# Eight routed experts in tiles of 128 slots, with repeated weights not fetched again

**Trace summary.** How to read it: one execution, slowest core, us unless ns; L and a number is a source line. 1 busy time by engine, 2 the same in 40 slices (tenths; PEclk the granted TensorE clock), 3 DMA queues, 4 the chain that set the end, 5 groups by cost and what they waited for, 6 DMA issues and landing times. The chain is left out here.

```text
span 2856.5 us, 37030 instructions
## 1 busy us (share of the span) xinstructions
PE 2186.4 (77%) x13287; PEld 1446.1 (51%) x13287; DVE 1705.5 (60%) x4427; ACT 942.9 (33%) x1706; POOL 819.8 (29%) x776
## 2 busy tenths in 40 slices
PE   6887689967798684685678777678887877768796
PEld 3544468844553533363345343456666766535332
DVE  3753310036853768544485576768888887536586
ACT  0142312220052051232204465334444544335343
POOL 1001110024001005552100000777777777403000
PEclk8999679988998795897899897889988998889898
DMA  8210135527213416464500202622222222120000
GB/s 228 66 25 2 57 132 184 184 70 183 81 28 88 129 29 242 170 212 173 109 10 21 83 1 80 142 59 62 64 58 56 67 64 59 49 87 1 0 0 30
DMA packets 130841, 241.60 MB, mean 85 GB/s; under 512 B 39279, under 2 KB 78063, under 8 KB 126327
## 3 DMA queue, kind: packets, MB, share of 16 engines
q1 hardware_dynamic: 71423, 130.36, 15.8%
q0 software_dynamic: 51952, 100.65, 11.9%
q10 hardware_dynamic: 7296, 8.40, 1.0%
HBM read 251.10 MB, written 70.65 MB: 113 GB/s over the span
## 5 line engine op out<-in xcount | busy, mean ns | idle before, releaser
L2996 POOL DMA_INDIRECT L2f_G<-in_L2f_table,L2f_idx x512 | 531.4, 1038 | 176.2 <-issue 153.9
L3347 DVE CUSTOM_DVE_ANT_0 L2f_junk<-L2f_G,L2f_X 128x256 bf16<-128x256 f32 x512 | 182.9, 420 | 134.1 <-DMA L2f_G<-in_L2f_table,L2f_idx 133.8
L3071 PE MATMUL psum<-L2f_G,L2f_diag 128*128 128x256 f32 x768 | 187.8, 397 | 0.0
L3071 PEld LDWEIGHTS psum<-L2f_G,L2f_diag 128*128 128x128 f32 x768 | 151.4, 200 | 33.9 <-issue 8.8
L1192 PE MATMUL psum<-constb 128*128 128x256 bf16 x512 | 91.8, 285 | 74.1 <-PEq L994 39.3
L3048 PE MATMUL psum<-xT,L2f_mw 128*128 128x256 f32 x512 | 133.4, 408 | 10.3 <-DVE L2f_h L3353 10.3
L3211 ACT ACTIVATE L2f_diag<-const,L2f_actd 128x128 f32<-128x128 f32 x400 | 123.9, 388 | 30.1 <-DVE L2f_actd L3361 30.1
L2346 POOL DMA_INDIRECT picks_x<-L1f_rows,L1f_put x64 | 71.2, 1112 | 204.4 <-DVE L1f_sm L2559 185.2
L3048 PEld LDWEIGHTS psum<-xT,L2f_mw 128*128 128x128 f32 x512 | 105.9, 209 | 29.8 <-DVE L2f_h L3353 12.3
L1688 PE MATMUL psum<-L0f_xeT,L0f_we 128*128 128x256 f32 x480 | 107.7, 383 | 0.9 <-DVE L0f_xeT L1723 0.9
L3204 ACT ACTIVATE L2f_actd<-L2f_dots 128x9 f32<-128x9 f32 (+1 forms) x64 | 13.4, 210 | 284.3 <-DVE L2f_dots L3347 284.3
(11 more groups left out here) (668 smaller groups left out, 5043.9 us busy)
## 6 DMA issues: line engine op xcount, KB each, us to landing
L1f_we<-in_L1f_w SPq DMA_DIRECT2D x32, 384.0 KB, 10.4
picks_x<-zeros SPq DMA_DIRECT2D x16, 544.0 KB, 7.9
L1f_xe<-picks_x SPq DMA_DIRECT2D x32, 272.0 KB, 2.9
picks_y<-zeros SPq DMA_DIRECT2D x16, 512.0 KB, 6.6
L2f_G<-in_L2f_table,L2f_idx POOLq DMA_INDIRECT x512, 2.8
slots_x<-zeros POOLq DMA_DIRECT2D x8, 512.0 KB, 7.8
L1f_wb<-in_L2x_w SPq DMA_DIRECT2D x1, 4096.0 KB, 12.2
L1f_g<-picks_y SPq DMA_DIRECT2D x8, 512.0 KB, 12.7
```

The source lines that it names most:

```text
L2996: nc.gpsimd.indirect_dma_start(out=G[:, h, k, :], out_offset=None, in_=ins["L2f_table"], in_offset=bass.IndirectOffsetOnAxis(ap=IDX[:, t, ...
L3071: mm = nc.tensor.matmul(ps[:, MIX + t % 2, 0:D], diag[:, i % 2, k, :], row[:, D:2 * D], start=(h == 0 and k == 0), stop=(h == HEADS - 1 an ...
L3347: e = VE.tensor_tensor_reduce(out=junk[:, k, :], in0=row[:, 0:D], in1=X[:, t % 3, :], scale=1.0, scalar=0.0, op0=ALU.mult, op1=ALU.add, ac ...
```

**Starting point.**

- time, median of 3 runs: 2859.0 us (2856.73 to 2870.11)
- the profiled execution: its time, its span: 2858.27 us, 2856.5 us
- TensorE, VectorE, ScalarE, GpSimd busy, share of the span: 77%, 60%, 33%, 29%
- first layer, L1688: 480 passes, 128 partitions x 256: busy 107.7 us
- second layer, L1701: 480 passes, 128 partitions x 256: busy 106.1 us
- Gelu, L1715: 120: busy 50.4 us, 471 ns each
- weight gathers, L1476: 15: 955 ns each on GpSimd
- first of the first-layer passes to the end of the last copy of a result: 382.5 to 598.4 us
- TensorE busy from 390 to 570 us, granted clock there: 180.0 of 180 us, 1.00

**Computes.**

```python
expert_idx = jnp.argmax(router_probs, axis=-1)
expert_w = jnp.take_along_axis(router_probs, expert_idx[:, None], axis=1)[:, 0]
out = jnp.zeros_like(x_flat)
for e in range(NUM_EXPERTS):                                   # 8
    h = jax.nn.gelu(x_flat @ w1[e] + b1[e], approximate=False) # 256 -> 1024
    y = h @ w2[e] + b2[e]                                      # 1024 -> 256
    sel = expert_idx == e
    out = out + jnp.where(sel, expert_w, 0.0)[:, None] * y
```

**Modification.** A tile has 128 slots, and there are 2048/128 + 7 = 23 of them. The weight table is cut in two, first layer with bias, and second layer, with a gather and a buffer pair for each; the first layer's buffer is refilled as soon as the first layer of the tile two before has been through Gelu. Where a tile has the same expert as the tile two before, its row numbers are set past the end of the table, and the gather, which now checks bounds, moves nothing.

```diff
-    TILE = 256
-    TQ = TILE // P
+    TILE = P
     TILES = T // TILE + E - 1
-        we = sb("we", [P, 2, WROW])
-        def gather_weights(t):
-            nc.gpsimd.indirect_dma_start(out=we[:, t % 2, :], out_offset=None, in_=ins["L0f_w"],
-                                         in_offset=bass.IndirectOffsetOnAxis(ap=weight_row[:, t:t + 1], axis=0))\
-                .then_inc(s[got[t % 2]].sem, 16)
+        wu, wd = sb("wu", [P, 2, DH * F + FT]), sb("wd", [P, 2, FT * D])
+        def gather_up(t):
+            nc.gpsimd.indirect_dma_start(out=wu[:, t % 2, :], out_offset=None, in_=ins["L0f_up"],
+                                         in_offset=bass.IndirectOffsetOnAxis(ap=weight_row[:, t:t + 1], axis=0),
+                                         bounds_check=E * P - 1, oob_is_err=False).then_inc(s[got[t % 2]].sem, 16)
+        def gather_down(t):
+            nc.gpsimd.indirect_dma_start(out=wd[:, t % 2, :], out_offset=None, in_=ins["L0f_down"],
+                                         in_offset=bass.IndirectOffsetOnAxis(ap=weight_row[:, t:t + 1], axis=0),
+                                         bounds_check=E * P - 1, oob_is_err=False).then_inc(s[got_down[t % 2]].sem, 16)
...
-                    gather_weights(0)
+                    gather_up(0)
+                    gather_down(0)
                     for t in range(NT):
                         pool.wait_ge(s["row_ready"].sem, s["row_ready"].at(t + 1))
                         nc.gpsimd.indirect_dma_start(
                             out=c.slots_x[:, :], out_offset=bass.IndirectOffsetOnAxis(ap=slot[:, t:t + 1], axis=0),
                             in_=rows[:, t, :], in_offset=None).then_inc(s["put"].sem, 16)
-                    gather_weights(1)
+                    gather_up(1)
+                    gather_down(1)
...
-                    V.tensor_copy(weight_row[:, :], owner[:, :]).then_inc(s["routed"].sem, 1)
+                    V.memset(held[:, 0:2], 0.0)
+                    link(V.tensor_tensor(held[:, 2:TILES], owner[:, 2:TILES], owner[:, 0:TILES - 2], ALU.is_equal))
+                    V.scalar_tensor_tensor(weight_row[:, :], held[:, :], float(E * P), owner[:, :], ALU.mult, ALU.add)\
+                        .then_inc(s["routed"].sem, 1)
...
                     for t in range(2, TILES):
+                        pool.wait_ge(s["hidden"].sem, s["hidden"].at(FT * (t - 1)))
+                        gather_up(t)
                         pool.wait_ge(s["down_pe"].sem, s["down_pe"].at(t - 1))
-                        gather_weights(t)
+                        gather_down(t)
...
                                 mm = nc.tensor.matmul(ps[:, f // 2, (f % 2) * TILE:(f % 2 + 1) * TILE],
-                                                      we[:, k, j * F + f * P:j * F + f * P + P], xeT[:, k, j, :],
+                                                      wu[:, k, j * F + f * P:j * F + f * P + P], xeT[:, k, j, :],
                                                       start=(j == 0), stop=(j == DH - 1))
...
-                        for q in range(TQ):
-                            for f in range(FT):
-                                if q == 0:
-                                    pe.wait_ge(s["hidden"].sem, s["hidden"].at(FT * k + f + 1, n, 2 * FT))
-                                mm = nc.tensor.matmul(ps[:, 6 + k, q * D:(q + 1) * D], h[:, k, f, q * P:(q + 1) * P],
-                                                      we[:, k, W2 + f * D:W2 + (f + 1) * D], start=(f == 0), stop=(f == FT - 1))
+                        pe.wait_ge(s[got_down[k]].sem, s[got_down[k]].at(16, n, 16))
+                        for f in range(FT):
+                            pe.wait_ge(s["hidden"].sem, s["hidden"].at(FT * k + f + 1, n, 2 * FT))
+                            mm = nc.tensor.matmul(ps[:, 6 + k, 0:D], h[:, k, f, :], wd[:, k, f * D:(f + 1) * D],
+                                                  start=(f == 0), stop=(f == FT - 1))
```

More of the change, by code:

```diff
@@ L72 @@
                    ("bq", 2), ("bk", 2), ("bv", 256), ("bo", 2), ("bow", 256)),
-    "L0f": columns(("gate", 2 * 8), ("rank", 8), ("b2", 256), ("tile", 16), ("lane", 1)),
+    "L0f": columns(("gate", 2 * 8), ("rank", 8), ("b2", 256), ("tile", 24), ("lane", 1)),
     "L3a": columns(("in", 2 * 512), ("out", 2 * 256), ("bin", 4), ("bout", 2), ("conv", 6), ("cb", 2), ("la", 2),
@@ L1460, in moe_top1_stage @@
     NT = T // P
-    TILE = 256
-    TQ = TILE // P
+    TILE = P
     TILES = T // TILE + E - 1
-    WROW = DH * F + FT * D + FT
-    got = ("got_even", "got_odd")
+    B1 = DH * F
+    got, got_down = ("got_even", "got_odd"), ("got_head0", "got_head1")
     with ExitStack() as ctx:
@@ L1488, in moe_top1_stage @@
             passed = sb("passed", [P, TILES, E], F32, part)
-            owner = sb("owner", [P, TILES], F32, part)
+            owner, held = sb("owner", [P, TILES], F32, part), sb("held", [P, TILES], F32, part)
             gt = sb("gt", [E, T], F32, part)
@@ L1618, in moe_top1_stage @@
         with ExitStack() as part:
-            xe = sb("xe", [P, 2, TQ, D], F32, part)
+            xe = sb("xe", [P, 2, D], F32, part)
             xeT = sb("xeT", [P, 2, DH, TILE], F32, part)
             h = sb("h", [P, 2, FT, TILE], F32, part)
-            ye = sb("ye", [P, 2, TQ, D], F32, part)
+            ye = sb("ye", [P, 2, D], F32, part)
             x_in = ("x_even", "x_odd")
             y_out = ("y_even", "y_odd")
-            W2, B1 = DH * F, DH * F + FT * D
             def loop(eng, tile):
@@ L1637, in load @@
                     def load(t, k):
-                        sp.dma_start(xe[:, k, :, :], c.slots_x[bass.ds(t * TILE, TILE), :].rearrange("(q p) d -> p q d", p=P))\
-                            .then_inc(s[x_in[k]].sem, 16)
+                        sp.dma_start(xe[:, k, :], c.slots_x[bass.ds(t * TILE, TILE), :]).then_inc(s[x_in[k]].sem, 16)
                     def store(n, k):
                         sp.wait_ge(s["y_done"].sem, s["y_done"].at(k + 1, n, 2))
-                        sp.dma_start(c.slots_y[bass.ds((2 * n + k) * TILE, TILE), :].rearrange("(q p) d -> p q d", p=P),
-                                     ye[:, k, :, :]).then_inc(s[y_out[k]].sem, 16)
+                        sp.dma_start(c.slots_y[bass.ds((2 * n + k) * TILE, TILE), :], ye[:, k, :]).then_inc(s[y_out[k]].sem, 16)
                     load(0, 0)
@@ L1673, in turn @@
                         pe.wait_ge(s[x_in[k % 2]].sem, s[x_in[k % 2]].at(16 * (k // 2 + 1), n, 16))
-                        for q in range(TQ):
-                            for j in range(DH):
-                                mm = nc.tensor.transpose(ps[:, 4, j * TILE + q * P:j * TILE + q * P + P],
-                                                         xe[:, k % 2, q, j * P:(j + 1) * P], c.ident)
+                        for j in range(DH):
+                            mm = nc.tensor.transpose(ps[:, 4, j * P:(j + 1) * P], xe[:, k % 2, j * P:(j + 1) * P], c.ident)
                         mm.then_inc(s["turned"].sem, 1)
@@ L1715, in tile @@
                             nc.scalar.activation(h[:, k, f, :], ps[:, f // 2, (f % 2) * TILE:(f % 2 + 1) * TILE], ACT.Gelu,
-                                                 bias=we[:, k, B1 + f:B1 + f + 1]).then_inc(s["hidden"].sem, 1)
+                                                 bias=wu[:, k, B1 + f:B1 + f + 1]).then_inc(s["hidden"].sem, 1)
                     loop(act, tile)
@@ L1722, in columns_of @@
                         dve.wait_ge(s["turned"].sem, s["turned"].at(k + 1, n, 2))
-                        nc.vector.tensor_copy(xeT[:, k % 2, :, :], ps[:, 4, :].rearrange("p (j q) -> p j q", j=DH))\
+                        nc.vector.tensor_copy(xeT[:, k % 2, :, :], ps[:, 4, 0:DH * P].rearrange("p (j q) -> p j q", j=DH))\
                             .then_inc(s["evac_a"].sem, 1)
@@ L1731, in tile @@
                         dve.wait_ge(s[y_out[k]].sem, s[y_out[k]].at(0, n, 16))
-                        nc.vector.tensor_copy(ye[:, k, :, :], ps[:, 6 + k, :].rearrange("p (q d) -> p q d", q=TQ))\
-                            .then_inc(s["y_done"].sem, 1)
+                        nc.vector.tensor_copy(ye[:, k, :], ps[:, 6 + k, 0:D]).then_inc(s["y_done"].sem, 1)
                     columns_of(0, 0)
@@ L1737, in moe_top1_stage @@
             for k, n in dict(turned=TILES, evac_a=TILES, hidden_pe=TILES * FT // 2, hidden=TILES * FT, down_pe=TILES,
-                             y_done=TILES, x_even=even, x_odd=odd, y_even=even, y_odd=odd, got_even=even, got_odd=odd).items():
+                             y_done=TILES, x_even=even, x_odd=odd, y_even=even, y_odd=odd, got_even=even, got_odd=odd,
+                             got_head0=even, got_head1=odd).items():
                 s[k].base += n
@@ L3690, in layout @@
     f["w_L0f"] = _pack("L0f", gate=_rows(g("gate_w")), rank=_wide(np.arange(8, 0, -1, dtype=np.float32)),
```

(5 more changed lines are left out.)

**Estimate beforehand.** The prediction took TensorE to set the pace where the change acts, with fetches just fitting: 2859 - 37 (shorter tiles) + 6 (3 gathers and routing, 3 semaphores and registers) = 2828 us, with 2817 to 2846 us for 8 times in 10.

**Effect.** The kernel now needs 1.7% less time.

The kernel after takes 2812.86 us (median of 4 runs, 2805.04 to 2817.8) against 2861.26 us (median of 4 runs) for the kernel before, a ratio of 0.9832 with a 95% interval of 0.9812 to 0.9851. That is 48 us less, with an interval of 43 to 54 us. The forecast was 2828 us with a range from 2817 us: right in direction, too small by a third.

What follows compares the result with a forecast made beforehand.

Steps and rivals of the forecast that it cites:

- TensorE fills the loop: Expert tile loop: TensorE sets the pace, a 256-slot tile's 14.25 us being filled by both layers' matmuls and the transposes.
- The size of a tile: Expert tile loop: a 128-slot tile takes 7.7 us, 23 take 177 us against 214 us before, 37 us less.
- the first layer's pass halves with its columns: First-layer matmuls: 32 passes moving 128 columns instead of 256 take 3.7 us where they took 7.07 us.
- the weight load hides: First-layer passes: loading new weights adds no time at 128 columns, at most 0.122 us a pass, more likely 0.115.
- The 3 us for semaphores and registers in shorter bursts: Tile loop: shorter bursts hide semaphores and registers less well, costing about 3 us.
- The 3 us for longer routing and more gathers ahead of the loop: Around the row scatter: one more gather ahead, one behind, 0.95 us each and a gap, slightly longer routing; together 3 us.
- fetches fit: Weight fetches in the loop: 2.1 MB need about 5.7 us of all queues within a 7.7 us tile; just fits.
- the window from issue to need: Weight fetches in the loop: the two halves are asked for about 11 us before they are needed.

**Why the prediction was too small.**

The main cause of the measured outcome is the number of slots, padding included, that TensorE works through. The kernel before ran 15 tiles of 256 slots at 14.25 us, the kernel after runs 23 tiles of 128 slots at 7.25 us: 213.8 against 166.8 us. Per slot they cost nearly the same (55.7 and 56.6 ns), so the gain is that of 2944 slots for 3840. In the profiles the loop, from the first first-layer pass to the end of the last copy of a result, went from 215.9 to 169.7 us, and this 46.2 us is nearly all of the 48 us (2861.3 to 2812.9 us) by which the kernel became faster. With 21 small tiles in place of 23 the loop was 14.8 us shorter again, though the two left out fetched nothing. The forecast had 31 us less for the kernel. Of the 17 us that it lacked, 10 are in the time of a tile, 3 in a term for semaphores that did not exist and 2 in the time ahead of the loop; the other 2 are within what one kernel scatters.

Point by point:

- That TensorE fills the loop and keeps filling it with small tiles was right. The small tiles' passes had 0.6 us of idle time ahead of them in all.
- The size of a tile was the term that failed. The prediction put 7.7 us a tile, 177 us for 23, and 37 us saved; measured were 7.25 us, 166.8 us for 23, and 46.2 us saved in the loop. Over half of the 0.45 us is the transposes: the prediction left about 0.46 us for them (7.7 less 3.54 and 3.7), though the change halves their number; measured were 0.22 us. The rest is an error of reading. Both layers were worked out from printed lengths of bursts, which hold the last pass's overlap with the next burst. For the second layer it halved 7.07 us, where a burst takes 6.91 us from its start to the start of the next, and had 3.54 us (measured: 3.46). For the first it took 3.7 us (measured: 3.57), from 16 passes of a later stage that start at 2135.94 and are printed with 1.95 us; it allowed for part of the overlap and put 0.115 us a pass. The next row of TensorE in that timeline is

```profile
2137.73 0.38 PE L3030 MATMUL psum<-const,xT 128*128 128x128 f32 x2
```

and so those passes take 1.79 us, 0.112 us each, which makes 3.58 us for 32. From start to start the old tile was 6.91, 0.43 and 6.91 us; with 32 passes at 0.112 us, half the transposes and half the second layer the sum would have been 7.25 us, as measured.

- That the first layer's pass halves with its columns was right only just, and the prediction did not see how just. It said that the weight load hides. With only 64 of the 128 columns computed a pass still took 0.113 us against 0.112 us, so at 128 columns the floor of a pass, most likely its load, is already reached. With tiles of 64 slots the first layer's passes would by this be no shorter.
- The 3 us for semaphores and registers in shorter bursts did not exist: the bursts follow one another without a gap, and 3.57, 0.22 and 3.46 us make the whole 7.25.
- The 3 us for longer routing and more gathers ahead of the loop were 0.8. The first pass starts at 384.3 us and not 382.5, but 1.0 us of that was there before the first instruction that the change touches. The longer routing costs 0.5 us, and the first load of slots stands 1.7 us further behind the first gather (33.8 for 32.1 us); from that load to the first pass it takes 1.4 us less (3.3 for 4.7 us), since load, transposes and copy are half as large.
- That fetches fit was right, and skipping was not even needed: with all 23 tiles fetching, the DMA engines 91% busy and 327 GB/s moved, the kernel took 2808.7 us, the same within the scatter of its runs, and TensorE waited for none. What was needed is the cut into two gathers, the first of them issued as soon as its buffer is free; smaller pieces and earlier issue were not tried apart. With one gather a tile TensorE waited for weights and the loop took 201.2 us with skipping and 210.9 us without; that last one, with nothing but the small tile, was only 0.4% faster than before (2847.5 us). The cut widens the window from issue to need, to 9.3 us for the first layer's half and 10.1 us for the second's (the prediction had said 11), for fetches that land after 6.05 and 6.55 us in the median; with all tiles fetching the longest were 8.5 and 8.4 us, so the first layer's half had 0.8 us to spare. In one piece the window would be a tile less the 0.85 us to the issue, 6.4 us, for a fetch that lands after 9.3.
- The cut and the skipping alone, with tiles of 256 slots, changed nothing (ratio 1.0011, interval 0.9995 to 1.0026). So the two parts are worth 0.4% and nothing singly and 1.7% together: the small tile makes the fetch the next limit, and the cut removes it.
- The range was also too narrow for what the kernel itself scatters. One and the same kernel gave 2802 to 2818 us over nine runs, and the stages behind the change differed by up to 11 us from profile to profile.

**What to carry to other kernels.**

Take the period of a loop from one start to the next and split it at the starts in between; the lengths of bursts hold the overlap of their last piece. And scale the small terms too: the transposes, 3% of the old tile, were over half of the error in the new one. When tiles of routed tokens shrink, the gain is the padding saved, until a pass comes down to the time that it takes however few columns it moves; and the time in which a buffer must be refilled shrinks with the tile, so ask at once which part of the buffer can be released first. A prefetch issued ahead of a barrier between parts of a program may hold up the barrier: issue it behind, if what comes behind does not need it at once.

**What the runs showed of the hardware that was not expected.**

- A float32 pass that loads 128 new weight columns took 0.112 us with 128 moving columns and 0.113 us with 64, at a granted clock of 1.00 (2.4 GHz); with 256 moving columns it took 0.216 us. That this floor is the load's is inferred; no run changes the load alone.
- The first load behind the barrier came 1.1 us after the last weight gather had landed, in the kernel before (376.7 and 377.8 us) as in the kernel after (379.9 and 381.0 us), with nothing in the program waiting for that gather; in seven more profiles it came 1.0 to 1.1 us after the landing too, for landings 7.4 to 9.4 us after the issue. With tile 1's gathers moved behind it, the first load of the next part came 4.4 us after the last scatter and not 11.9.
- A gather of 2.1 MB took 9.3 us (median) from issue to landing in the loop with small tiles, two gathers of 1.05 MB each, partly at the same time, 6.05 and 6.55 us (medians of those that moved data; 6.8 and 7.0 us where every tile fetches). The Trainium skill, in the section "Anatomy of one DMA — SWDGE (gpsimd) path" of "DMA: Bandwidth & Descriptors", fits such a transfer with 2.0 us and 436 bytes a ns. By that rule they would take, as an estimate, 6.8 and 4.4 us; the measured landings are longer, and the measurement decides. Other transfers run beside them here; whether that is the reason was not tried.
- A gather whose 128 row numbers all lie outside the bounds moved nothing, yet cost GpSimd 1.0 us and reported 2.1 us or more after its issue.
